# The second mixture of experts on sorted tiles of tokens, and two variance scalings moved into ScalarE's root

### Which function is being tuned?

```python
def _L1_ffn_ref(x, router_w, router_bias, Wu, Wg, Wd, Su, Sg, Sd):
    flat = x.reshape(Bx * Tx, D)                     # 1024 x 256
    logits = flat @ router_w.T                       # 1024 x 16
    scores = jax.nn.softmax(logits, axis=-1)
    _, topk_idx = jax.lax.top_k(logits + router_bias, 2)
    topk_scores = jnp.take_along_axis(scores, topk_idx, axis=-1)
    topk_scores = topk_scores / topk_scores.sum(-1, keepdims=True)
    combine = jnp.einsum('nk,nke->ne', topk_scores, jax.nn.one_hot(topk_idx, 16))
    for e in range(16):
        h = silu(flat @ Wu[e]) * (flat @ Wg[e])
        out = out + combine[:, e:e + 1] * (h @ Wd[e])
    out = out + silu(flat @ Su[0]) * (flat @ Sg[0]) @ Sd[0]

def _layernorm(x, g, b):                             # of each head of q and k in _L1_attn_ref
    mu = jnp.mean(x, axis=-1, keepdims=True)
    var = jnp.mean(jnp.square(x - mu), axis=-1, keepdims=True)
    return (x - mu) * jax.lax.rsqrt(var + EPS) * g + b
x = x + _L1_ffn_ref(_layernorm(x), ...)              # the last stage of the program
```

### What was edited?

Sorted tiles, and the scaling in the root.

In the second mixture the tokens' normalised rows are stored to memory, the two choices of each token are ranked by expert (two products with constant matrices, scans), and the 2048 (token, expert) pairs are laid out in 31 tiles of 128 slots, each of one expert. A product of one-hot matrices gives each slot its token's number. POOL fetches each tile's rows by an indirect transfer, PE turns them and takes them through the expert whose number it has loaded in a register, with plain f32 products; SP stores each tile's result, and POOL fetches two results for each token at the end. The shared expert's two products, plain f32 too, run ahead of the tiles. Weights lie in other places, and part of them load later. In the norms, `mv` goes straight to the root with the guard as its bias; in the head norms the scale 1/128 and the guard are the root's scale and bias.

```diff
+TILES1 = (2 * B * T + E1 * (P - 1)) // P
@@ PE
-            for n in range(2 * E1X + 2):
-                if n < 2 * E1X:
-                    up1(("u1", n), "act", 0, n)
-                    up1(("g1", n), "dve", 1, n)
-                if n >= 2:
-                    down1(n - 2)
+            def tile_tokens():
+                ps = begin("ids", "dve")
+                for n in range(2 * NT):
...
+                    last = mm(ps[:, 0:64], e_B[:, n, :], e_A[:, n, :, :].rearrange("p s j -> p (s j)"), n == 0, n == 2 * NT - 1)
...
+            def rows_turned(j):
+                pe.wait_ge(tile_back[j % 8], 16 * (j // 8 + 1))
+                turn(("ex", j), "dve", [e_x[:, j % 8, kc * P:(kc + 1) * P] for kc in range(KC)])
+            def tile_up(j):
+                pe.wait_ge(*banks.emptied(("ex", j)))
+                ps = begin(("eu", j), "dve")
+                for kc in range(KC):
+                    last = mm(ps[:, 0:2 * P], e_xT[:, j % 2, kc, :], m_wug[:, bass.ds(of_tile[j], 1), kc, :],
+                              kc == 0, kc == KC - 1)
+                last.then_inc(filled, 1)
+            def hidden_turned(j):
+                pe.wait_ge(*banks.emptied(("eu", j)))
+                turn(("eh", j), "act", [e_h[:, j % 2, :]])
+            def tile_down(j):
+                pe.wait_ge(*banks.emptied(("eh", j)))
+                ps = begin(("ey", j), "act")
+                mm(ps[:, 0:C], e_hT[:, j % 2, :], m_wd[:, bass.ds(of_tile[j], 1), :]).then_inc(filled, 1)
+            logits1()
+            shared_up(0)
+            rank1()
+            for n in range(1, 4):
+                shared_up(n)
+            tile_tokens()
+            pe.wait_ge(*banks.emptied(("sg", 3)))
+            for t in range(NT):
+                out_product(("sd", t), [(e_hs[:, it, t * P:(t + 1) * P], m_wd[:, E1 + it, :]) for it in range(2)])
+            pe.wait_ge(eid_ready, 1)
+            of_tile = [pe.value_load(e_eid[0:1, j:j + 1], min_val=0, max_val=E1 - 1) for j in range(TILES1)]
+            for j in range(-1, TILES1 + 2):
+                if j + 1 < TILES1:
+                    rows_turned(j + 1)
+                if 0 <= j < TILES1:
+                    tile_up(j)
+                if 0 <= j - 1 < TILES1:
+                    hidden_turned(j - 1)
+                if 0 <= j - 2:
+                    tile_down(j - 2)
@@ ACT
+                nc.scalar.activation(rstd[:, 4 * g:4 * g + 4], mv[:, 4 * g:4 * g + 4, 1], ACT.Sqrt,
+                                     bias=guard[:, 0:1]).then_inc(std_ready, 1)
+                    nc.scalar.activation(a_ss[:, (n - 1) % 4, :], a_ss[:, (n - 1) % 4, :], ACT.Sqrt, bias=guard[:, 0:1],
+                                         scale=1.0 / P).then_inc(hstd_ready, 1)
+            for j in range(TILES1 + 2):
+                if j < TILES1:
+                    gate(j)            # Silu of the first 128 columns
+                if 0 <= j - 1 < TILES1:
+                    hidden_out(j - 1)  # copy, 128 columns
+                if 0 <= j - 2:
+                    result_out(j - 2)  # copy, 256 columns
@@ DVE
-                V.tensor_scalar(a_ss[:, n % 4, :], a_ss[:, n % 4, :], 1.0 / P, LN_EPS, ALU.mult, ALU.add).then_inc(hvar_ready, 1)
+            for j in range(-1, TILES1):
+                if j + 1 < TILES1:
+                    rows_out(j + 1)    # copy, 256 columns
+                if j >= 0:
+                    gated_tile(j)      # product, 128 columns
+            for t in range(NT):
+                dve.wait_ge(*banks.emptied(("sd", t)))
+                dve.wait_ge(both_back[t], 32)
+                V.scalar_tensor_tensor(X[:, t, :], e_yg[:, t, 0, :], e_w[:, 0, t:t + 1], X[:, t, :], ALU.mult, ALU.add).then_inc(both_added, 1)
+                dve.wait_ge(both_added, t + 1)
+                V.scalar_tensor_tensor(X[:, t, :], e_yg[:, t, 1, :], e_w[:, 1, t:t + 1], X[:, t, :], ALU.mult, ALU.add).then_inc(x_final, 1)
@@ POOL
+            pool.wait_ge(xs1_stored, 32)
+            pool.wait_ge(ids_ready, 1)
+            for j in range(TILES1):
+                if j >= 8:
+                    pool.wait_ge(*banks.filled(("ex", j - 8)))
+                G.indirect_dma_start(e_x[:, j % 8, :], None, xs1, IndirectOffsetOnAxis(ap=e_ids[:, j:j + 1], axis=0),
+                                     bounds_check=B * T - 1, oob_is_err=False).then_inc(tile_back[j % 8], 16)
+            for i in range(4):
+                pool.wait_ge(tile_sent[i], 16 * len(range(i, TILES1, 4)))
+            for t in range(NT):
+                for k in range(2):
+                    G.indirect_dma_start(e_yg[:, t, k, :], None, ys1, IndirectOffsetOnAxis(ap=e_idx[:, k * NT + t:k * NT + t + 1], axis=0),
+                                         bounds_check=TILES1 * P - 1, oob_is_err=False).then_inc(both_back[t], 16)
@@ SP
+            for j in range(TILES1):
+                sp.wait_ge(*banks.emptied(("ey", j)))
+                sp.dma_start(ys1[j * P:(j + 1) * P, :], e_y[:, j % 4, :]).then_inc(tile_sent[j % 4], 16)
             for t in range(NT):
+                sp.wait_ge(x_final, t + 1)
                 sp.dma_start(ov[t], X[:, t, :]).then_inc(stored, 16)
```

More of the change, by code:

```diff
@@ L39 @@
 E1X = E1 + 2
+EARLY1 = 10
+LOADS1 = 4 + 2 * 4 + 4 + 2
+TILES1 = (2 * B * T + E1 * (P - 1)) // P
 HKV = 4
@@ L253, in decoder @@
         m_rb = at("m_rb", 164992, [P, E1])
[L254 to L262, removed]
+        e_c = at("e_c", 47104, [P, 512])
@@ new lines, in decoder @@
+        e_iota, e_tiles, e_j, e_p = e_c[:, 0:P], e_c[:, 128:160], e_c[:, 160:192], e_c[:, 192:193]
+        e_high, e_limit, e_keep, e_trim = e_c[:, 193:209], e_c[:, 209:217], e_c[:, 217:345], e_c[:, 345:473]
+        e_oh = at("e_oh", 49152, [P, 2, NT, E1])
+        e_any = at("e_any", 50176, [P, E1, NT])
+        e_incl = at("e_incl", 50688, [P, E1, NT])
+        e_rank = at("e_rank", 51200, [P, E1, NT])
+        e_cmp = at("e_cmp", 51712, [P, E1, 8])
+        e_nt = at("e_nt", 52224, [P, E1])
@@ new lines, in decoder @@
+        e_end = at("e_end", 52288, [P, E1])
+        e_base = at("e_base", 52352, [P, E1])
+        e_sel = at("e_sel", 52480, [P, 2, NT, E1])
+        e_slot = at("e_slot", 53504, [P, 2, NT])
+        e_idx = at("e_idx", 53568, [P, 2 * NT], U32)
+        e_qu = at("e_qu", 53632, [P, 2 * NT], U32)
+        e_q = at("e_q", 53696, [P, 2 * NT])
+        e_jq = at("e_jq", 53760, [P, 2 * NT])
+        e_s = at("e_s", 53824, [P, 2, NT])
+        e_w = at("e_w", 53888, [P, 2, NT])
+        e_sum = at("e_sum", 53952, [P, NT])
@@ new lines, in decoder @@
+        e_idf = at("e_idf", 54016, [P, 32])
+        e_ids = at("e_ids", 54144, [P, 32], U32)
+        e_ef = at("e_ef", 54272, [P, 32])
+        e_eid = at("e_eid", 54400, [P, 32], U32)
+        e_past = at("e_past", 54528, [P, 32, E1])
+        e_B = at("e_B", 56576, [P, 2 * NT, P], BF16)
+        e_one = at("e_one", 60672, [P, 2 * NT, 32], BF16)
+        e_A = at("e_A", 61696, [P, 2 * NT, 2, 32], BF16)
+        e_hs = at("e_hs", 102400, [P, 2, B * T])
+        e_su = at("e_su", 110592, [P, 4, HALF])
@@ new lines, in decoder @@
+        e_x = at("e_x", 118784, [P, 8, C])
+        e_xT = at("e_xT", 126976, [P, 2, KC, P])
+        e_st = at("e_st", 129024, [P, 2, P])
+        e_h = at("e_h", 130048, [P, 2, P])
+        e_hT = at("e_hT", 131072, [P, 2, P])
+        e_y = at("e_y", 132096, [P, 4, C])
+        e_yg = at("e_yg", 136192, [P, NT, 2, C])
+        xs1 = nc.dram_tensor("token_rows_6", [B * T, C], F32, kind="Internal").ap()
+        ys1 = nc.dram_tensor("tile_results_6", [TILES1 * P, C], F32, kind="Internal").ap()
@@ L298, in decoder @@
         res_back = [sem(f"token_results_loaded_{t}") for t in range(NT)]
[L299 to L304, removed]
+        xs1_stored = sem("token_rows_stored")
+        choice_ready = sem("two_choices_ready")
+        onehot_ready = sem("slot_one_hots_ready")
+        eid_ready = sem("tile_experts_ready")
+        ids_ready = sem("tile_tokens_ready")
+        sh_silu = sem("shared_gates_ready")
+        tile_silu = sem("tile_gates_ready")
+        tile_back = [sem(f"tile_rows_loaded_{i}") for i in range(8)]
+        tile_sent = [sem(f"tile_results_sent_{i}") for i in range(4)]
+        both_back = [sem(f"both_results_loaded_{t}") for t in range(NT)]
+        both_added = sem("both_results_added")
+        x_final = sem("output_rows_ready")
         stored = sem("output_stored")
@@ L315, in decoder @@
         ones_set = sem("ones_set")
+        guard_set = sem("variance_guard_set")
         w_exp = sem("rwkv_exp_ready")
@@ L907, in logits1 @@
                 last.then_inc(filled, 1)
[L909 to L929, removed]
-                    last.then_inc(filled, 1)
@@ L932, in _, with shared_up @@
-            logits1()
-            for n in range(2 * E1X + 2):
-                if n < 2 * E1X:
-                    up1(("u1", n), "act", 0, n)
-                    up1(("g1", n), "dve", 1, n)
-                if n >= 2:
-                    down1(n - 2)
+            def shared_up(n):
```

(122 more changed lines are left out.)

75 lines of the change are left out of this document (49 added, 26 removed).

### Where does the old version spend its time?

How to read it: one execution, slowest core, us unless ns; L and a number is a source line. 1 busy time by engine, 2 the same in 40 slices (tenths; PEclk the granted TensorE clock), 3 DMA queues, 4 the chain that set the end, 5 groups by cost and what they waited for, 6 DMA issues and landing times.

```text
span 1470.6 us, 21064 instructions
## 1 busy us (share of the span) xinstructions
PE 1371.9 (93%) x7552; PEld 891.6 (61%) x7552; DVE 878.8 (60%) x1561; ACT 657.9 (45%) x1676; POOL 861.6 (59%) x789
## 2 busy tenths in 40 slices
PE   7999989999999999999989558998999989899998
PEld 4865545555555555555558434446777845578887
DVE  5756665666666666666513449995662147565555
ACT  4711123444444444444412217886661258733332
POOL 1284016889888888888841528885441036516554
PEclk9999988999999999999998769998999989989999
DMA  8401110000000000000036210000000042000000
GB/s 245 126 15 36 30 42 5 12 8 8 8 10 10 8 8 10 10 8 8 8 123 188 83 48 1 1 1 1 1 1 26 1 131 66 2 1 1 1 1 29
DMA packets 53374, 48.64 MB, mean 33 GB/s; under 512 B 18048, under 2 KB 49688, under 8 KB 52760
## 3 DMA queue, kind: packets, MB, share of 16 engines
q1 hardware_dynamic: 52504, 45.20, 11.2%
q0 software_dynamic: 768, 2.10, 0.4%
HBM read 34.18 MB, written 4.72 MB: 26 GB/s over the span
## 4 chain that ended last, share of the span: by engine, by line
PE 81%; ACT 6%; DVE 6%; issue 3%; POOL 3%; DMA 1%; POOLq 0%; DVEq 0%; SPq 0%; ACTq 0%
PE PS L434 76%; PE PS L442 4%; ACT s_sc L1173 2%; DVE s_mx L1567 1%; ACT a_m L1131 1%; POOL a_m L1779 1%; DVE HN L1277 1%; PE PS L588 1%; POOL a_m L1773 1%; ACT a_sq L1140 1%; ACT QKT L955 1%; DVE pm L1388 1%; POOL PWS L1720 0%; POOL slot_rows L1759 0%; PE PS L617 0%
## 5 line engine op out<-in xcount | busy, mean ns | idle before, releaser
L1720 POOL TENSOR_TENSOR PWS<-PWS 128x1024 f32<-128x1024 f32 x160 | 379.9, 2374 | 68.4 <-ACT PWS L1071 52.2
L1071 ACT ACTIVATE PWS<-PS 128x512 f32<-128x512 f32 (+1 forms) x416 | 227.9, 595 | 277.3 <-PE PS L434 264.9
L1388 DVE TENSOR_REDUCE pm<-PS 128x2 f32<-128x1024 f32 x192 | 227.4, 1220 | 77.0 <-PE PS L434 76.5
L434 PE MATMUL PS<-PWS,KVR 128*64 128x256 f32 (+1 forms) x1664 | 206.7, 386 | 0.0
L434 PE MATMUL PS<-QALL,KH 128*128 128x512 f32 (+1 forms) x416 | 187.2, 450 | 1.5 <-ACT PWS L1071 1.5
L434 PE MATMUL PS<-QM,KL 68*128 68x512 f32 (+1 forms) x416 | 165.9, 399 | 0.0
L434 PEld LDWEIGHTS PS<-PWS,KVR 128*64 128x64 f32 (+1 forms) x1664 | 109.5, 136 | 85.8 <-issue 34.5
L1794 POOL TENSOR_SCALAR s_sc<-s_sc,s_ri 128x128 f32<-128x128 f32 (+1 forms) x256 | 104.3, 429 | 94.6 <-DVE s_ri L1574 94.6
L434 PEld LDWEIGHTS PS<-QALL,KH 128*128 128x128 f32 (+1 forms) x416 | 77.6, 186 | 71.9 <-issue 35.9
L1173 ACT ACTIVATE s_sc<-PS,s_nb 128x128 f32<-128x128 f32 (+1 forms) x256 | 104.6, 432 | 4.5 <-DVE s_nb L1570 4.5
L1567 DVE TENSOR_REDUCE s_mx<-PS 128x2 f32<-128x512 f32 (+2 forms) x112 | 65.7, 611 | 50.0 <-PE PS L434 50.0
(11 more groups left out here) (281 smaller groups left out, 2796.3 us busy)
## 6 DMA issues: line engine op xcount, KB each, us to landing
QALL<-qlo SPq DMA_DIRECT2D x32, 128.0 KB, 2.4
QM<-QALL SPq DMA_DIRECT2D x64, 64.0 KB, 2.0
f_w<-in_L_ffn_w_dram SPq DMA_DIRECT2D x2, 2048.0 KB
a_nat<-in_L_attn_w_qkv_dram SPq DMA_DIRECT2D x1, 3072.0 KB, 21.4
x_wq<-in_L_xattn_Wq_dram SPq DMA_DIRECT2D x1, 2048.0 KB, 11.0
x_wo<-in_L_xattn_Wo_dram SPq DMA_DIRECT2D x2, 1024.0 KB, 8.0
a_wo<-in_L_attn_w_o_dram SPq DMA_DIRECT2D x1, 2048.0 KB, 21.0
m_wd<-in_L_ffn_Wd_dram SPq DMA_DIRECT2D x1, 2048.0 KB, 8.4
```

The source lines that it names most:

```text
L434: return nc.tensor.matmul(o, a, b, start=start, stop=stop, **kw)
L1071: nc.scalar.activation(PW[c][0:rows, j * HALF:(j + 1) * HALF], PS[0:rows, k % 2 * 512:(k % 2 + 1) * 512], ACT.Exp).then_inc(p_ready, 1)
L1388: ins = V.tensor_reduce(pm[u % 2][:, :, i // 3, i % 3], src, AX, ALU.max)
L1720: G.tensor_tensor(ACC[:, :], PW[0][:, :] if i == 0 else ACC[:, :], PW[i + 1][:, :], ALU.add).then_inc(acc_step, 1)
```

### What were the times without the change?

| what | us |
|---|---|
| time, median of three runs | 1479.85 (1478.49 to 1483.96) |
| the profiled execution's own time | 1472.4 |
| its span | 1470.6 |
| PE busy / DVE / ACT / POOL, whole span | 1371.9 / 878.8 / 657.9 / 861.6 |
| 1305 to 1312 us (logits): PE busy, granted clock | 6.76, 0.50 |
| 1312 to 1460 us (experts): PE busy, DVE, ACT, POOL, granted clock | 148.00, 86.11, 58.38, 79.91, 0.99 |
| 1460 to 1471 us (end of the stage, stores): PE busy | 3.84 |
| 885 to 1000 us (queries and keys): PE busy, DVE, ACT, POOL | 101.11, 104.14, 95.69, 98.53 |
| one DVE operation on 128x128 while the experts are chosen | 0.29 |

### What was predicted before the run?

Last stage bound by PE. Tiles from 1342 to 1407, then the end, give a span of about 1439 against 1470.6, 32 us gained; about 7 from queries and keys, 1 or 2 from norms: 40 less, 1439 us, range 1417 to 1460.

### Did it help?

Run time went down by 2.8%.

| | before, us | changed, us | ratio (95% interval) |
|---|---|---|---|
| first comparison, medians of 4 runs each | 1479.17 | 1436.51 | 0.9721 (0.9695 to 0.9747) |
| second comparison, with the experiments (11 and 6 runs) | 1472.7 | 1437.9 | 0.9759 (0.9728 to 0.9789) |
| profiled executions: time | 1472.4 | 1436.23 | |
| profiled executions: span | 1470.6 | 1434.4 | |

The change makes the kernel faster by 35 to 43 us. The changed kernel took the same time in both comparisons; the kernel before took 1479.2 us in one and 1472.7 in the other. The two traces differ by 36.2 us, and it is those 36 us that can be explained.

What follows compares the result with a forecast made beforehand.

Steps and rivals of the forecast that it cites:

- The pace of a tile: Last stage: two products, one for the result and three transposes, about 1.8 us, 2.1 with gaps; 65 us for 31 tiles.
- The strongest way to the other side: Tiles' short products run with gaps at the 1.2 GHz clock, 3.7 us a tile: adds 50 us, ends at 1490.
- The first tile: Last stage: logits end at 1312, routing partly hidden behind shared products, tiles start at about 1342, register loads included.
- The end: After the tiles: last result's copy and store 3.5 us, sixteen fetches 21, landing 2 to 3, additions and last store about 5.
- The scaling in the root: Queries and keys: ACT idles 0.35 us a unit, 14 us over 40 units, about 7 gained; norms 1 or 2 more.

### Why was the prediction right, and where its terms were off?

The forecast was 1439 us, 40 less than before, because the last stage was bound by PE and the change takes most of PE's work out of it. The kernel took 1436.5 us, and 1437.9 when it was timed again, against 1479.2 and 1472.7 before. The direction, the bound and the total held. Several terms were off, and they cancelled: in the last stage the first tile came 12 us later than forecast, the tiles took 11 us less and the end 3 us less, and the scaling brought much less than its 8 or 9 us. That the number came so near is also luck in the baseline. 40 us off the traced 1472.4 us would have been 1432 us, and the traced gain is 36.2.

**The main cause.** The dense mixture kept PE busy without a break for 148.0 us at a granted clock of 0.99, the experts over all tokens. The tiles need 53.8 us for the chosen pairs of token and expert, since 31 tiles of 128 slots stand in place of 128 (16 experts times 8 groups of 128 tokens), although a slot's products cost more than before: 1.63 us for 128 slots against 148.0 / (36 x 4) = 1.03. The kernel's time follows the number of tiles: with 15 of the 31 left out it took 1404.7 us, 33.2 less than 1437.9, and its last stage was 34.1 us shorter. 23.9 us of that lie in the tiles, near 15 times 1.63 us, and 9.6 in the pause ahead of them, where 15 register loads were missing. The last stage as a whole shrank from 165.4 us to 131.3, and those 34.1 us are nearly all of the 36.2 between the two traces.

**The pace of a tile: right in what sets it, 2.1 us were too many.** The step was "two products into 256 columns, one more for the result and three transposes, about 1.8 us, with gaps and register addresses 2.1". Measured are 1.63 us: the products take the 0.87 and 0.43 us that the rows gave, three transposes take 0.33 instead of 0.47, and there are neither gaps nor a cost of the register address; with constant addresses a tile still took 1.63 us. The transposes had been priced by a row of 0.66 us for four, which is 0.165 each and not the 0.15 to 0.16 that was read from it, and in the tile loop they take 0.11 us each. The strongest way to the other side, tiles with gaps at the 1.2 GHz clock, didn't come: the granted clock was 0.50 for the first 4 us of the tiles and 1.00 from 1357 to 1401 us, with PE busy all the time. The 31 tiles take 53.8 us instead of 65, 11 us less, a slow start included. With half of a tile's first product left out the pace fell to 1.20 us, so PE sets it; but then the stores of the results, 128 KB a tile, held up ACT's copies, and the kernel took 1429.7 us, 8.2 less than 1437.9 instead of the 13 less that 31 times 0.43 would give.

**The first tile: 12 us late.** The prediction let the tiles start 37 us after the start of the logits, "register loads included", with no price for them. Logits and shared expert make 28 us of that, so 9 were left for the routing and the loads. The tiles began 49.0 us after. The routing hid behind the shared expert's products: PE waited 1.0 us for it. The shared expert's first of four passes took 6.4 us at a granted clock of 0.50, where the other three took 10.5 together, and its second product took 7.2. But then PE ran no product for 16 us. With 31 register loads the pause is 15.91 us and with 16 it is 6.27, so a load costs 0.64 us; 31 of them would be 19.8, and the missing 4 us probably ran while queued products were still at work. With constants in place of the loads the pause vanished and the kernel took 1417.8 us, 20.1 less than 1437.9, of which 18.2 lie in the last stage. About 2 us of those are the clock, at its lower level behind the pause: the first tile's first two products take 2.07 us in place of 1.13.

**The end: 32 us forecast, 28.6 measured.** The step was sixteen fetches issued one after the other, 21 us, between a store and a landing. It holds: with eight fetches in place of sixteen the kernel took 1426.7 us, 11.2 less. The terms around them were a little shorter than the sum had: copy and store of the last result took 3.0 us instead of 3.5, and the additions and the last store about 3 instead of 5. An indirect fetch stands with 1.00 us on POOL, issues follow each other every 1.30 us, and the data land 2.8 us after the issue. The Trainium skill's page "Perfetto Trace Analysis", in its section "DMA Instruction — SWDGE (GPSIMD)", says that for such a transfer the profiler's end is when the descriptors have been generated, not when the data have moved. The trace agrees, as the last fetch's 1.00 us on POOL ends 1.8 us before its data land.

**The scaling in the root: 8 or 9 us forecast, at most 2.4 in the time.** The prediction took 7 us from the queries and keys, for the 0.35 us that ACT idled behind each of 40 scalings, and 1 or 2 us from the norms. With that part alone in the kernel before, the time was 1471.4 us against 1471.8 (ratio 0.9995, 0.9984 to 1.0006). DVE was relieved of 12 us in 55, but one group of tokens still takes 14.07 us, after 14.20; PE is busy for 50.55 of 55 us and POOL for 47.84, which leaves little to gain. Much of ACT's idle time only changed its place: the waits of the stage put 11.3 us of it on DVE's scaling before, and after the change ACT waits 12.6 us for PE's products where it had waited 5.6; its new root also takes 0.30 us in place of 0.21. Which of PE and POOL would have to give way first wasn't tried.

The traces show where the rest went. From the norm ahead of the queries and keys to the norm behind the attention it is 278.1 us with the scaling in the root and 281.8 before, so 3.7 us did come, about half of the 7. A later stage then took 115.5 us instead of 112.6, with PE at a granted clock of 0.50 for some 8 us more. In two traces of kernels with the same code up to the last stage that stage took 110.9 and 112.5 us, so it varies from execution to execution, and there is one trace alone of the kernel before. What the timed runs show is the sum: 0.4 us, at most 2.4.

Why the scaling had cost 0.75 us for four elements a partition, when a reciprocal of the same shape takes 0.17, is in the timeline before:

```profile
932.69 1.27 POOL L1773 TENSOR_TENSOR a_m<-a_m,a_m 128x512 f32<-128x512 f32 x1 [0.20 <-DVE a_m L1542]
933.24 0.75 DVE L1546 TENSOR_SCALAR a_ss<-a_ss 128x4 f32<-128x4 f32 x1
```

The scaling starts inside POOL's product and ends 0.03 us after it (933.96 and 933.99). So do all 40 of them, by 0.02 to 0.03 us; the first started earlier in the product, took 0.81 us and ended 0.03 us after it as well. In the norms a DVE operation of the same kind on four elements takes 0.17 us (L1273), and the one at 1299.72 us has no POOL instruction beside it. The Trainium skill's page "SBUF — State Buffer", section "Who interferes with whom", says that DVE and GpSimd share a pair of ports, that a DVE instruction in a mode that uses both pairs, which a tensor_scalar can enter, contends with GpSimd, and that whoever issues first holds the shared pair for the whole instruction while the other blocks. By that rule the scaling waited for POOL's product, and the rows agree. No run here took POOL's work away to show it alone.

**What stays open.** The first comparison's 42.7 us is 6.5 us more than the traces differ by. In the later comparisons the kernel before took 1471.8 and 1472.7 us, near its profiled 1472.4, and the changed kernel was where it had been. So those 6.5 us belong to the kernel before in that one comparison, and what made it slower there isn't known.

### What carries over to other kernels?

When a dense computation becomes a sorted one, price three things from rows: the pace of a tile by the engine's own records back to back, the serial parts that neither side had before (here 16 us of register loads and 21 us of fetches at the end, more than half of the tiles' own time), and the transfers of a tile against its pace. Register loads in a row stop the engine that makes them; they may belong where that engine still has queued work, or in between the tiles, which wasn't tried here.

Idle time before an instruction is no gain to be had as it stands if two other engines are nearly full in the same stretch. Here ACT waited 11.3 us for the scaling, PE was busy for 92% and POOL for 87% of the window, and the stages became 3.7 us shorter. Look for the busiest engine of the window first, and take from the idle row only what it leaves. A few us in a trace can also be given back by the clock of a later stage, so take what a small change is worth from timed runs.

### What did the runs show of the hardware that was not expected?

- A register load from SBUF on PE's queue costs 0.64 us, from the pause of 15.91 us with 31 loads and 6.27 with 16, if all of them cost the same.
- Products whose moving operand has its address from a register run as fast as those with a constant one: 0.86 to 0.87 us for the two products of a tile in both.
- Stores and indirect fetches together: at one tile of 128 KB in and 128 KB out every 1.63 us a store lands in 2.4 us (median) and no copy waits; at 1.20 us a tile the copies waited 6.8 us in all for their stores, and the DMA engines were busy for 0.90 of the 14 us around it.
- A VectorE scaling of four elements a partition took 0.75 us beside GpSimd's product, with its end 0.02 to 0.03 us behind the product's in all 40 cases, against 0.17 us for a reciprocal of the same shape and for a like operation in the norms.
- The same code ahead of the last stage had a stage of 110.9 to 115.6 us in seven traces, with the granted clock at 0.50 for some 8 us more in a long one than in a short one.
